# The first layer norm and its query groups placed in other steps of a software pipeline

## The edit

The three lags of the first layer norm go down by two. The delays of batches 0 and 1 go up by two, which leaves those two batches where they were. For the others the offsets of the three groups within a batch change from 1, 2, 5 to 0, 3, 4. In steps modulo 8, from batch 2 on:

| work | before | after |
|---|---|---|
| statistics | 2 | 0 |
| output of the layer norm, next x load | 3 | 1 |
| query groups (2, 2 and 1 blocks of 128 columns) | 5, 6, 1 | 2, 5, 6 |
| store of the queries | 2 | 7 |
| high loads of the batch at work | 2 | 2 |
| low loads of the next batch | 5 | 5 |

```diff
-LAG_STATS = -14
-LAG_LN = -13
-LAG_QT = -12
+LAG_STATS = -16
+LAG_LN = -15
+LAG_QT = -14
...
-DELAYS = (4, 3)
+DELAYS = (6, 5)
...
                     if b < len(DELAYS) and s == LAG_QT + KV * b + DELAYS[b] + group:
                         return 3 * b + group
-                    if b >= len(DELAYS) and s == LAG_QT + KV * b + (1, 2, 5)[group]:
+                    if b >= len(DELAYS) and s == LAG_QT + KV * b + (0, 3, 4)[group]:
                         return 3 * b + group
```

## The computation

```python
def _L0_xattn_ref(q, k, v):            # q: (8, 256, 512); k = v = ctx: (8, 256, 128)
    D, G = 16, 4                       # 32 query heads, 8 key heads
    qh = q.reshape(B, S, 8, G, D).transpose(0, 2, 3, 1, 4)
    kh = k.reshape(B, S, 8, D).transpose(0, 2, 1, 3)
    vh = v.reshape(B, S, 8, D).transpose(0, 2, 1, 3)
    scores = jnp.einsum('bkgsd,bktd->bkgst', qh, kh) / math.sqrt(D)
    out = jnp.einsum('bkgst,bktd->bkgsd', jax.nn.softmax(scores, axis=-1), vh)
    return out.transpose(0, 3, 1, 2, 4).reshape(B, S, E)

def _mx_linear(x, w):                  # block floating point, blocks of 32
    return jnp.einsum('bsh,oh->bso', _q_act(x), _q_w(w))

x = x + _L0_xattn_ref(_layernorm(x), ctx, ctx)
h = _layernorm(x)
inter = silu(_mx_linear(h, w_gate)) * _mx_linear(h, w_up)      # 512 -> 2048
x = x + _mx_linear(inter, w_down)                              # 2048 -> 512
```

## Where the time went without the edit

| | us | share of the span |
|---|---|---|
| span of the profiled execution | 597.2 | |
| that execution's own time | 598.98 | |
| DVE (VectorE) busy | 511.0 | 86% |
| PE (TensorE) busy | 468.2 | 78% |
| ACT (ScalarE) busy | 364.4 | 61% |
| POOL (GpSimd) busy | 340.8 | 57% |

### Profiler output for the unedited kernel

The page is one execution under the profiler, slowest core; times in us unless marked ns, Lnnn a source line. Parts: engine busy times, 40 slices in busy tenths (PEclk is TensorE's granted clock), DMA queues, the critical chain, the costliest instruction groups (busy, mean ns, idle before and its releaser), DMA issues. The chain is left out here.

```text
span 597.2 us, 10623 instructions
## 1 busy us (share of the span) xinstructions
PE 468.2 (78%) x3308; PEld 238.5 (40%) x3360; DVE 511.0 (86%) x1001; ACT 364.4 (61%) x667; POOL 340.8 (57%) x396
## 2 busy tenths in 40 slices
PE   0525546777687999799979997997998999986775
PEld 0213323334333554455435444544454544442331
DVE  5997999899866889789969997897899997678884
ACT  7645347565865766686658666674666666752431
POOL 5886565556442446555635664564457456656674
PEclk9999998686989999999989999999899999998997
DMA  6496769192809522780549073708441400000000
GB/s 227 145 174 181 186 139 151 59 196 68 81 3 164 59 25 65 118 100 3 118 66 98 4 136 42 67 4 137 49 53 38 38 20 2 20 19 0 20 18 36
DMA packets 62263, 46.70 MB, mean 78 GB/s; under 512 B 4096, under 2 KB 52992, under 8 KB 62208
## 3 DMA queue, kind: packets, MB, share of 16 engines
q1 hardware_dynamic: 54800, 32.52, 36.7%
q10 hardware_dynamic: 7408, 13.50, 7.4%
HBM read 33.55 MB, written 12.06 MB: 76 GB/s over the span
## 5 line engine op out<-in xcount | busy, mean ns | idle before, releaser
L694 DVE TENSOR_REDUCE nm<-scores 128x2 f32<-128x512 f32 x256 | 172.6, 682 | 33.8 <-PE scores L873 32.7
L534 ACT ACTIVATE pt<-scores 128x512 f32<-128x512 f32 x256 | 151.5, 598 | 48.5 <-PE scores L892 46.6
L873 PE MATMUL scores<-kT,qT 96*128 96x256 bf16 x512 | 106.1, 295 | 34.9 <-DMA qT<-q_scratch 16.7
L457 POOL TENSOR_TENSOR ffn<-ffn,u_inv 128x512 fp8e4<-128x512 f32 x64 | 67.2, 1049 | 110.1 <-DVE u_inv L680 109.8
L892 PE MATMUL scores<-qT,kT 99*128 99x512 bf16 x256 | 101.1, 399 | 6.1 <-DVE nm L694 5.5
L488 POOL TENSOR_TENSOR ffn<-ffn,u_exp 128x512 bf16<-128x512 fp8e4 x64 | 67.3, 1051 | 32.3 <-DVE ffn L762 32.3
L873 PEld LDWEIGHTS scores<-kT,qT 96*128 96x128 bf16 x512 | 49.7, 105 | 86.8 <-ACT pt L534 26.0
L466 POOL TENSOR_TENSOR ffn<-ffn,wscale 128x1024 bf16<-128x1024 bf16 x24 | 45.7, 1902 | 49.9 <-DVE ffn L754 49.9
L598 ACT ACTIVATE ffn<-gate_ps 128x512 f32<-128x512 f32 x64 | 38.2, 597 | 52.2 <-PE gate_ps L977 52.2
L1031 PE MATMUL wabs<-wT,ffn 128*128 128x512 bf16 x242 | 65.8, 390 | 2.8 <-ACT ffn L609 1.8
L977 PE MATMUL gate_ps<-wT,ffn 128*128 128x512 bf16 x246 | 65.9, 388 | 2.0 <-DVE ffn L807 1.5
(11 more groups left out here) (85 smaller groups left out, 771.7 us busy)
## 6 DMA issues: line engine op xcount, KB each, us to landing
qT<-q_scratch SPq DMA_DIRECT2D x96, 128.0 KB, 6.4
q_scratch<-qTs SPq DMA_DIRECT2D x8, 960.0 KB, 5.9
xr<-in_x SPq DMA_DIRECT2D x8, 512.0 KB, 8.3
out<-xr SPq DMA_DIRECT2D x16, 256.0 KB, 2.3
xr<-in_L_ffn_w_gate ACTq DMA_DIRECT2D x6, 512.0 KB, 4.2
kT<-q_scratch SPq DMA_DIRECT2D x48, 64.0 KB, 6.4
xr<-in_L_ffn_w_up ACTq DMA_DIRECT2D x5, 512.0 KB, 5.9
xr<-in_L_ffn_w_down ACTq DMA_DIRECT2D x5, 512.0 KB, 4.1
```

The source lines that it names most:

```text
L457: gp.tensor_tensor(blocks(u8), blocks(u[v % 2]), spread(u_inv[:, :]), ALU.mult, saturate=False).then_inc(u8_done, 1)
L534: sc.activation(pt[g % 2][:, tc, hp * 512:hp * 512 + 512], s_bank["exp", 4 * g + n][:, :], ACT.Exp, scale=float(D) ** -0.5).then_inc(exp_d ...
L694: ve.tensor_reduce(nm[:, b % 2, c, h:h + 2], scores, AX.X, ALU.max, negate=True).then_inc(max_done, 1)
L873: last = te.matmul(s_bank["max", 4 * g + n][:, j * S:j * S + S], qT[b % 2][0:KROWS, G * kv + 2 * hp + j, c * P:c * P + P], kT[b % 3][0:KRO ...
```

## A guess before measuring

VectorE and TensorE were taken as nearly full, with one long TensorE gap per batch behind the queries' store. 595.5 us less 16, plus 2.5 for steps and start, gave 582, stated as 581; 574 to 590 in 8 of 10 cases.

## Timing with the edit

New time over old: 0.9734, so faster.

The kernel after takes 580.9 us (median of four runs, 579.83 to 581.58), beside 596.68 us for the kernel before in the same comparison: a ratio of 0.9734, 95% interval 0.9693 to 0.9775, or 15.8 us less. In a second comparison the unchanged kernel after took 581.97 us: a ratio of 0.9711, interval 0.9651 to 0.9771, to the four fast executions of the kernel before, of 596.51 to 602.03 us (three more, of 605.64 to 607.89 us, fell in a slower state and are left out of the ratio). The profiled execution took 581.13 us and its span was 579.2 us.

What follows compares the result with a forecast made beforehand.

Steps and rivals of the forecast that it cites:

- the queries' own work: In a batch preparing next queries: their matmuls and statistics, which stay, put at about 2 of the 5.2 us difference.
- The stall: First score matmul of heads 16 to 31: TensorE waits for qT's high half; 3.2 us back per batch, 16 in five.
- The fuller steps: Steps 0 (both layer norms on VectorE) and 2 (query group, hidden transposes on TensorE): give back about 1 us in all.
- The stall at the start: First copy for batch 2 waits for batch 1's store, issued one step before: 1 to 2 us, once.
- The strongest way to the other side: High loads late by themselves, x load ahead keeping the stall; start's waits and fuller steps add 3 us: 599 us.

## Looking back

### Why the prediction was right

**The main cause.** The gain is the place of the 960 KB store of the next batch's queries in the sync engine's DMA queue. Before, it stood directly ahead of the six loads of the upper query heads (768 KB) and made them 3.2 to 3.6 us late in each of five batches; the change moves the last query group three steps sooner, and with it the store, to three steps ahead of the loads (the prediction counted five; nothing in its sum uses the number). With only the order of these two in the queue swapped, and all compute where it was, the kernel took 578.05 us beside 601.38 us of the kernel before (ratio 0.9623); the change gives ratios of 0.9734 and 0.9711 in two comparisons. With an unused store of the same size put back ahead of the loads in the changed kernel, the time was 596.33 us and the waits were back.

**The DMA engines drain the queue in its order.** In the trace before, the store is issued at 291.16 us, the loads from 291.69 on, and TensorE goes on at 304.33; after the change the loads leave at 337.93 and have landed at about 345.6. That is 12.6 us from the first load's issue against 7.7, and the 4.9 us between them are near the 5.9 us that a store takes to land. The store did not hold the loads up in the sync engine: they left 11.7 us behind the loads of the maxima (280.02 us), and 11.2 us behind them with the order swapped (271.06, 282.27). The time is lost behind their issue. The Trainium skill, in "DMA: Bandwidth & Descriptors", section "Queues, rings and completion order", says that on each DMA engine descriptors are consumed in ring order, and that the sync engine has one row of rings; the trace and the experiment with the swapped order agree.

**The sum came out right, by terms that were each off.** The prediction took 3.2 us of gain per batch: a batch of 56.3 us, less 51.15 us without any queries, less 2 us for the queries' own work. The traces can be cut at two points of the pipeline, the copies of the row maxima into qT in steps 12 and 52, with five batches between them. The kernel after and the swapped kernel have two traces each, given with a stroke:

| span, us | start to step 12 | steps 12 to 52 | step 52 to end | whole |
|---|---|---|---|---|
| before | 148.3 | 275.8 | 173.1 | 597.2 |
| after | 145.3 / 147.5 | 260.1 / 259.2 | 173.8 / 173.9 | 579.2 / 580.6 |
| before, store and loads swapped | 147.5 / 146.6 | 254.1 / 254.7 | 174.0 / 173.1 | 575.6 / 574.4 |

- The stall cost more than its wait. The prediction let it give back 3.2 us per batch, near the mean wait of 3.3. By the swapped kernel it was (275.8 - 254.1) / 5 = 4.3 us. The rest goes with the clock. The second to the fifth of the five batches last 55.28, 57.39, 55.30 and 57.32 us before, and 51.78, 52.07, 52.07 and 52.32 swapped: 3.5, 5.3, 3.2 and 5.0 us less, for waits of 3.43, 3.58, 3.16 and 3.27 us. Where the stall cost no more than its wait, within 0.1 us, the mean granted clock of the batch was 1.00; where it cost 1.7 us more, it was 0.97. Behind the 3.58 us gap of the second of these the granted clock fell to 0.53, near the lower level of 1.2 GHz, from 305 to 307 us, and score matmuls took 0.63 us instead of 0.38; from 307 to 309 it was 0.62. By these two figures 1.7 us of full clock are missing (an estimate), the size of the difference. In the swapped kernel and after the change the clock stays at 1.00 from 180 to 480 us, where its mean was 0.98. Why the clock fell behind two of the gaps and not behind the other two was not tried.
- The queries' own work, put at 2 us, is about 1.0: in the swapped kernel a batch with the next batch's queries takes 52.15 us (245.12 to 401.58 us, three batches), the one without 51.13.
- The fuller steps were put at 1 us in all. They cost 4.5 to 6.0 us between the two cuts (259.2 - 254.7 and 260.1 - 254.1), 1.0 to 1.2 in a full batch. VectorE has the statistics of both layer norms in one step, and TensorE waits longer for its score banks: 10.6 us in all instead of 5.5, and 9.2 with only the layer norm moved. In the last of the five batches, which has the query groups in their new steps but no statistics of the first layer norm any more, the kernel after is 0.3 to 0.4 us faster than the swapped one. So where the clock stood at 1.00 the cost goes with the statistics; in the first batch, with the clock at 0.86 against 0.96, it is 1.6 to 3.2 us and not explained.
- The stall at the start, put at 1 to 2 us, didn't come. The store of batch 1 was issued at 64.43 us and took 5.6 us to land, and ScalarE made the first copy for batch 2 at 70.02, right behind the end of its other work at 70.00: the store was just in time. The start to step 12 differs by 2.2 us between two traces of the same kernel, so no gain or loss there is shown.

Together the five batches got 3.1 to 3.3 us shorter each (275.8 less 260.1 or 259.2), where the forecast was 3.2 less 0.2 for the steps. The hit is in part luck: the forecast of 581 us stands on the right cause, but the stall was worth some 5 us more over the five batches than it put, the placement cost 3.5 to 5 us more, and these two errors cancelled. A stall at the start, put at 1.5 us, was a third, smaller one. The trace before ran at 598.98 us, 2.3 us above the median of its kernel, so the stall of a typical execution can be a little smaller than 4.3 us.

**The strongest way to the other side** was that the loads would be late by themselves, with the x load now ahead of them. They aren't, but only by about 2.4 us: a third of a store, 320 KB, ahead of them left the time at 582.75 us and made TensorE's weight loads wait 1.8 us in all, and a whole one brought 11.5 us of waits back.

### What to carry to other kernels

A long wait for a DMA that recurs once per round is to be followed back along its queue: look at what was issued just ahead of it, and ask whether that could go behind it. Here a swap of two issues in one queue was worth as much as moving the whole chain of work that feeds the store, and it left the steps in balance. When work is moved between steps of a pipeline, count the busy time of the fullest engine in the step that receives it; two layer norms' statistics in one step of VectorE went with 1.0 to 1.2 us more per batch here, though its busy time in all stayed at 510 to 511 us. And compare several traces of one kernel, batch by batch: a mean over unlike batches hid where this cost lies.

### What the runs showed of the hardware

The granted TensorE clock was at the lower level for most of the stretch from 60 to 115 us of the kernel after in one profile (mean 0.53), and not in another of the same kernel (0.94). The page's row of the first:

```profile
PEclk9999555669897999999999999999999999997987
```

and that of the second:

```profile
PEclk9999999758896999999999999999999999997987
```

The next loads of the maxima into qT left at 116.26 us in the first and at 116.17 in the second. In this stretch VectorE is busy 53.2 of 55 us and TensorE waits, so there the clock of an engine that has slack cost nothing; the first profile's mean clock of 0.916 against 0.956 before says nothing of the time. In the full batches from 180 to 480 us, where TensorE is busy 287 of 300 us after the change, it does matter: behind two of four stalls the clock fell, and these two cost 1.7 us more than the others. Two stretches of the kernel before behind one of them, whose gap ended at 304.33 us (the clock is the last but two figure):

```profile
305.00:307.00 2.00, 2.00 (x10) 1.11 (x9) 1.65 (x5) 1.04 (x2) 0.39 (x1) 0.53 0.00 0
307.00:309.00 2.00, 2.00 (x9) 0.79 (x7) 1.44 (x3) 0.65 (x2) 1.14 (x2) 0.62 0.00 0
```
